# Upsampling in a group-norm, resample and scan kernel: inputs on both halves of TensorE's rows, two products side by side

**Profiler page.** The page is one execution under the profiler, slowest core; times in us unless marked ns, Lnnn a source line. Parts: engine busy times, 40 slices in busy tenths (PEclk is TensorE's granted clock), DMA queues, the critical chain, the costliest instruction groups (busy, mean ns, idle before and its releaser), DMA issues.

```text
span 1435.7 us, 45893 instructions; the slowest of 8 cores (1430.2 to 1435.7 us)
## 1 busy us (share of the span) xinstructions
PE 1313.5 (91%) x19992; PEld 927.7 (65%) x19992; DVE 846.7 (59%) x1338; ACT 664.9 (46%) x1506; POOL 433.1 (30%) x665
## 2 busy tenths in 40 slices
PE   5899999998999998889989999999898999888897
PEld 5877863455557865557888778534555578554577
DVE  2512248949962369994453222598698524799654
ACT  2344314446654446654333443144466543566451
POOL 7000000006763126664220000000266540486541
PEclk9999999999999999989989999999999999899999
DMA  5000000001000010020010000000100000100001
GB/s 84 2 1 1 1 1 0 1 1 26 4 3 3 3 24 3 4 46 3 13 34 2 1 1 1 0 0 1 24 4 4 3 2 2 24 4 4 2 3 45
DMA packets 25734, 13.86 MB, mean 10 GB/s; under 512 B 24704, under 2 KB 25280, under 8 KB 25408
## 3 DMA queue, kind: packets, MB, share of 16 engines
q1 hardware_dynamic: 24336, 10.62, 3.7%
q10 hardware_dynamic: 1200, 0.30, 0.2%
HBM read 4.57 MB, written 3.15 MB: 5 GB/s over the span
## 4 chain that ended last, share of the span: by engine, by line
PE 77%; DVE 13%; issue 5%; ACT 2%; DMA 1%; DVEq 1%; ACTq 0%; SPq 0%; PEldq 0%
PE bank L905 9%; PE bank L666 7%; PE bank L654 7%; PE bank L888 5%; PE bank L848 5%; PE bank L813 5%; PE bank L714 4%; PE bank L834 4%; PE bank L740 4%; PE bank L752 4%; DVE arena L1378 4%; PE bank L786 4%; PE bank L634 3%; PE bank L527 3%; DVE r L1458 3%
## 5 line engine op out<-in xcount | busy, mean ns | idle before, releaser
L1206 POOL TENSOR_TENSOR arena<-wsuf,arena 128x96 f32<-128x96 f32 x256 | 125.1, 507 | 398.6 <-ACT wsuf L1082 398.6
L1458 DVE TENSOR_TENSOR r<-a,tri 128x768 f16<-128x768 f16 x256 | 212.4, 831 | 6.7 <-PE bank L813 6.7
L382 POOL TENSOR_TENSOR arena<-arena 128x384 f32<-128x384 f32 x128 | 148.9, 1163 | 132.3 <-ACT arena L1108 117.1
L1108 ACT ACTIVATE arena<-bank 128x384 f32<-128x384 f32 x256 | 126.0, 492 | 132.8 <-PE bank L813 132.3
L1206 POOL TENSOR_TENSOR arena<-ecum,arena 128x96 f32<-128x96 f32 x256 | 116.1, 476 | 126.5 <-PE bank L888 113.8
L813 PE MATMUL bank<-r,after 128*128 128x384 f16 x512 | 128.2, 333 | 27.5 <-DVE r L1458 25.9
L1507 DVE TENSOR_TENSOR arena<-arena,bank 96x512 f32<-96x512 f32 x64 | 63.8, 997 | 142.8 <-PE bank L905 142.8
L905 PE MATMUL bank<-arena 32*32 32x128 f32 x3072 | 139.6, 274 | 1.6 <-ACT arena L1139 1.6
L1043 ACT ACTIVATE arena<-arena 96x256 f32<-96x256 f32 x256 | 136.4, 534 | 2.6 <-DVEq L343 2.6
L1139 ACT ACTIVATE arena<-bank 96x512 f32<-96x512 f32 x128 | 75.6, 594 | 127.7 <-PE bank L888 127.7
L995 ACT ACTIVATE arena<-bank,bias 128x384 f32<-128x384 f32 x144 | 83.3, 581 | 107.6 <-PE bank L654 104.4
(11 more groups left out here) (166 smaller groups left out, 2090.3 us busy)
## 6 DMA issues: line engine op xcount, KB each, us to landing
arena<-dec SPq DMA_DIRECT2D x4, 780.0 KB, 7.3
arena<-in_x SPq DMA_DIRECT2D x2, 1536.0 KB, 12.9
out<-arena SPq DMA_DIRECT2D x8, 384.0 KB, 3.0
cst<-in_consts SPq DMA_DIRECT2D x1, 483.0 KB, 5.7
wbc<-in_wbc SPq DMA_DIRECT2D x1, 192.0 KB, 5.6
arena<-in_W2T ACTq DMA_DIRECT2D x1, 144.0 KB, 8.1
arena<-in_W ACTq DMA_DIRECT2D x1, 144.0 KB, 14.0
w1t<-in_W1T SPq DMA_DIRECT2D x1, 144.0 KB, 14.2
```

What stands on the lines that cost most here:

```text
L382: return eng.tensor_tensor(mk[:, c % WRING].rearrange("p (r t) -> p r t", r=R), ee[:, c % WRING].rearrange("p (r t) -> p r t", r=R), gm3[: ...
L1206: return tt(own_rows(c), rc(weight)[:, c, :].rearrange("p (g r) -> p g r", g=HALF).unsqueeze(3).broadcast_to((128, HALF, RH, N)), tok3[:, ...
L1458: v.tensor_tensor(r16[:, c % 2].rearrange("p k (t r) -> p k t r", r=R), a16[:, :, R * c:R * c + R].unsqueeze(2).broadcast_to((128, 2, Q, R ...
```

**Old kernel.**

- median of 3 runs: 1442.59 us (1440.85 to 1493.52)
- the profiled execution's own time, and its span: 1437.59 us, 1435.7 us
- PE busy in the span: 1313.5 us (91%)
- DVE, ACT, POOL busy: 59%, 46%, 30%
- `up_columns` of image 0, PE line 634: 24.40 to 47.21 us
- `up_rows` of image 0, PE line 642: from 50.12 us, last copy at 67.70 us
- `up_columns` of image 1, PE line 634: 736.56 to 759.73 us
- granted clock around the start of the latter: 0.50 (730 to 738 us), 0.53 (738 to 742), 1.00 after
- granted clock in image 0, 30 to 60 us: 1.00

**Reference program.**

```python
# x: (16, 64, 64, 96)
x = x + L0(gn(x))      # the change acts in here
x = x + L1(gn(x))      # 1x1 conv, 3x3 depthwise conv, SiLU, four-way selective scan, layer norm, 1x1 conv

def L0(x):             # per image and channel
    xu = upsample_fft(x)            # 64 x 64 -> finer grid, band-limited
    h = xu @ W1.T + b1              # 96 -> 384
    h = coef0 + coef1 * h + coef2 * h * h
    h = h @ W2.T + b2               # 384 -> 96
    return lowpass_fft(h)[::2, ::2] # back to 64 x 64
```

**Modification.** x lies on the lower 64 partitions in full, as before, and channels 48 to 95 of it also on the upper 64, by a second load; `up` lies on both halves, in a tensor of its own. In `up_columns` one product takes channel c on the array's rows 0 to 63 and the next one channel 48 + c on the rows 64 to 127; the first writes PSUM partitions 0 to 63, the other partitions 64 to 127 of the same bank. A job is now ten products, and there are ten jobs. Each is copied out in four parts: channels of either half, and of those the fine rows 0 to 47 to the lower and 48 to 95 to the upper partitions. In `up_rows` a fine row h and the row 48 + h are done one after the other, on the two halves of the array's rows, into two banks, and a pair of jobs is given out at once; the copies are as before, twenty jobs. The zeros in the unused rows, and the waits for them, are gone. Statistics come after each of the first seven jobs of the ten.

```diff
@@ -44,7 +44,9 @@
 PERBANK = 5
-NJOB = -(-C // PERBANK)
+CH = C // 2
+GH = GRID // 2
+NJOB = -(-CH // PERBANK)
 NBLK = L // 128
@@ -99,6 +101,7 @@
         assert CONST_N >= 512
+        up2 = sb("up2", GRID)
         w1t = sb("w1t", HID)
@@ -226,10 +229,10 @@
         xs3p = xs.rearrange("p (w c) -> p w c", w=W)
-        st_a3p = st_a.rearrange("p (h c) -> p h c", h=GRID)
+        st_a3p = st_a[:, 0:GH * C].rearrange("p (h c) -> p h c", h=GH)
         z3p = z.rearrange("p (c h) -> p c h", c=C)
         y13p = y1.rearrange("p (w c) -> p w c", w=W)
-        sta3 = st_a[0:W, :].rearrange("p (h c) -> p c h", h=GRID)
+        sta3 = st_a[:, 0:GH * C].rearrange("p (h c) -> p c h", h=GH)
         xu3 = xu[0:C, :].rearrange("p (h w) -> p h w", h=GRID)
...
@@ -324,7 +327,7 @@
         ENGINES = 4
-        JOBS = 2 * NJOB + 12 + 8
+        JOBS = 3 * NJOB + 12 + 8
         NLOAD, ACTLOAD = 21, 3
@@ -423,25 +426,31 @@
             def read(n, j, b):
-                k = min(PERBANK, C - j * PERBANK)
-                evacuate(n, sta3[:, j * PERBANK:j * PERBANK + k, :], b[0:W, 0:k * GRID].rearrange("p (c h) -> p c h", c=k))
+                k = min(PERBANK, CH - j * PERBANK)
+                for g in range(2):
+                    for hh in range(2):
+                        c0 = CH * g + j * PERBANK
+                        evacuate(n, sta3[W * hh:W * hh + W, c0:c0 + k, :],
+                                 b[W * g:W * g + W, 0:k * GRID].rearrange("p (c h) -> p c h", c=k)[:, :, GH * hh:GH * hh + GH], g + hh == 2)
             jobs(0, NJOB, mine, read, after)
 
         def up_rows(mine, evacuate, after={}):
             def read(n, j, b):
-                k = min(PERBANK, GRID - j * PERBANK)
-                evacuate(n, xu3[:, j * PERBANK:j * PERBANK + k, :], b[0:C, 0:k * GRID].rearrange("p (h w) -> p h w", h=k))
-            jobs(NJOB, NJOB, mine, read, after)
+                i, hh = divmod(j, 2)
+                k = min(PERBANK, GH - i * PERBANK)
+                h0 = GH * hh + i * PERBANK
+                evacuate(n, xu3[:, h0:h0 + k, :], b[0:C, 0:k * GRID].rearrange("p (h w) -> p h w", h=k), True)
+            jobs(NJOB, 2 * NJOB, mine, read, after)
 
         def down_rows(mine, evacuate):
             def read(n, j, b):
-                evacuate(n, y13[:, 8 * j:8 * j + 8, :], b[0:GRID, 0:8 * W].rearrange("p (c w) -> p c w", c=8))
-            jobs(2 * NJOB, 12, mine, read)
+                evacuate(n, y13[:, 8 * j:8 * j + 8, :], b[0:GRID, 0:8 * W].rearrange("p (c w) -> p c w", c=8), True)
+            jobs(3 * NJOB, 12, mine, read)
 
         def down_columns(img, dve, v, stats):
 
             for j in range(8):
-                n = 2 * NJOB + 12 + j
+                n = 3 * NJOB + 12 + j
                 dve.wait_ge(job_ready, img * JOBS + (n + 1))
@@ -464,9 +473,13 @@
             def load_x(n):
-                sp.dma_start(xs3, a["x"][n].rearrange("b h w c -> (b h) w c")).then_inc(x_in, 16)
+                x = a["x"][n].rearrange("b h w c -> (b h) w c")
+                sp.dma_start(xs3, x).then_inc(x_in, 16)
+                sp.dma_start(xs3p[H:2 * H, :, CH:C], x[:, :, CH:C]).then_inc(x2_in, 16)
 
             sp.dma_start(cst[:, :], a["consts"]).then_inc(const_in, 16)
+            for r in range(2):
+                sp.dma_start(up2[W * r:W * r + W, :], a["consts"][0:W, CONST_AT["up"][0]:CONST_AT["up"][1]]).then_inc(const_in, 16)
             load_x(slice(0, 1))
...
@@ -628,20 +641,41 @@
                 apart(pe)
-                if img == 0:
-                    pe.wait_ge(xs_padded, 1)
-                    apart(pe)
-                resample(C, PERBANK, lambda b, k, c: mm(
-                    b[0:W, k * GRID:(k + 1) * GRID], xs3p[:, :, c], K["up"], start=True, stop=True))
+                pe.wait_ge(x2_in, img * 16 + 16)
+                for j in range(NJOB):
+                    n = job[0]
+                    if n >= NBANK:
+                        drained(n - NBANK)
+                        apart(pe)
+                    b = bank[2 + n % NBANK]
+                    for k, c in enumerate(range(j * PERBANK, min(CH, (j + 1) * PERBANK))):
+                        for g in range(2):
+                            half = slice(W * g, W * g + W)
+                            i = mm(b[half, k * GRID:(k + 1) * GRID], xs3p[half, :, CH * g + c], up2[half, :],
+                                   start=True, stop=True, skip_group_check=True)
+                    i.then_inc(job_ready, 1)
+                    job[0] += 1
                 all_drained()
                 if img == 0:
                     fold()
 
-                pe.wait_ge(st_padded, img + 1)
                 apart(pe)
-                resample(GRID, PERBANK, lambda b, k, h: mm(
-                    b[0:C, k * GRID:(k + 1) * GRID], st_a3p[:, h, :], K["up"], start=True, stop=True),
-                    before={9: lambda: group_means(0), 17: lambda: shifts(0, shift_hidden)})
+                for j in range(NJOB):
+                    if j == 2:
+                        group_means(0)
+                    if j == 6:
+                        shifts(0, shift_hidden)
+                    n = job[0]
+                    for hh in range(2):
+                        drained(n + hh - NBANK)
+                    apart(pe)
+                    for k, h in enumerate(range(j * PERBANK, min(GH, (j + 1) * PERBANK))):
+                        for hh in range(2):
+                            half = slice(W * hh, W * hh + W)
+                            i = mm(bank[2 + (n + hh) % NBANK][0:C, k * GRID:(k + 1) * GRID], st_a3p[half, h, :], up2[half, :],
+                                   start=True, stop=True, skip_group_check=True)
+                    i.then_inc(job_ready, 2)
+                    job[0] += 2
                 all_drained()
@@ -969,9 +1003,11 @@
 
-                def evacuate(n, dst, src):
+                def evacuate(n, dst, src, last):
                     act.wait_ge(job_ready, img * JOBS + (n + 1))
-                    ac(dst, src, ACT.Copy).then_inc(job_act, 1)
+                    i = ac(dst, src, ACT.Copy)
+                    if last:
+                        i.then_inc(job_act, 1)
 
@@ -983,7 +1019,7 @@
                     exp_a()
-                up_rows(0, evacuate, {11: lambda: norm(0)})
+                up_rows(0, evacuate, {7: lambda: norm(0)})
                 ph.end()
@@ -1172,13 +1208,11 @@
 
-            nc.gpsimd.memset(xs[W:128, :], 0.0).then_inc(xs_padded, 1)
             for img in range(images):
-                apart(pool)
-                nc.gpsimd.memset(st_a[W:128 if img == 0 else C, :], 0.0).then_inc(st_padded, 1)
                 if img == 0:
 
-                    pool.wait_ge(st_padded, 1)
+                    nc.gpsimd.memset(xs3p[C:128, :, 0:CH], 0.0)
+                    nc.gpsimd.memset(st_a[C:128, GH * C:], 0.0)
                     nc.gpsimd.memset(arena[C:128, xu_at:QUIET], 0.0)
@@ -1238,8 +1272,6 @@
 
-                apart(pool)
-                nc.gpsimd.memset(xs[W:C, :], 0.0)
                 ph.end()
@@ -1290,9 +1322,11 @@
 
-                def evacuate(n, dst, src):
+                def evacuate(n, dst, src, last):
                     dve.wait_ge(job_ready, img * JOBS + (n + 1))
-                    v.tensor_copy(dst, src).then_inc(job_dve, 1)
+                    i = v.tensor_copy(dst, src)
+                    if last:
+                        i.then_inc(job_dve, 1)
 
@@ -1337,17 +1371,18 @@
                 dve.wait_ge(tr_dve, img * 4 + 4)
-                after = {2 * j + 1: (lambda j=j: stats(j)) for j in range(7)}
+                after = {j: (lambda j=j: stats(j)) for j in range(7)}
                 if img == 0:
 
-                    for k, j in enumerate((NJOB - 6, NJOB - 4, NJOB - 2, NJOB - 1)):
-                        after[j] = (lambda k=k: scale_weights(k))
+                    for k in range(KH + 1):
+                        j = NJOB - 1 - KH + k
+                        after[j] = lambda k=k, first=after.get(j): (first and first(), scale_weights(k))
                 up_columns(1, evacuate, after)
                 i = stats(7)
                 moments(i)
                 if img == 0:
                     keep_fold()
-                up_rows(1, evacuate, {10: lambda: variance(0), 14: scale_w1, 18: bias_layer0})
+                up_rows(1, evacuate, {6: lambda: variance(0), 10: scale_w1, 14: bias_layer0})
                 if img == 0:
                     layer1_constants()
                 ph.end()

```

More of the change, by code:

```diff
@@ L276, in y_bank @@
             return bank[6 + q % 2][0:C, :].rearrange("p (g c t) -> p g c t", g=HALF, c=YB)
-        loads, const_in, x_in, u_free, stored = sem("loads"), sem("const_in"), sem("x_in"), sem("u_free"), sem("stored")
+        loads, const_in, x_in, x2_in, u_free, stored = (sem(n) for n in ("loads", "const_in", "x_in", "x2_in", "u_free", "stored"))
         waited = sem("waited")
@@ L284, in build @@
         dve_own, act_own, pool_own = sem("dve_own"), sem("act_own"), sem("pool_own")
```

(4 more changed lines are left out.)

**Outcome.** Change in run time: -1.2%.

| | before | changed |
|---|---|---|
| device time, median | 1444.05 us (4 runs) | 1425.59 us (1422.45 to 1430.59, 4 runs) |
| ratio, 95% interval | | 0.9883 (0.984 to 0.9926) |
| the profiled execution's own time | 1437.59 us | 1423.90 us |
| its slowest span | 1435.7 us | 1422.1 us |

The kernel is 1.2% faster: 17 to 18.5 us where 24 to 25 were forecast.

The account below looks back on a forecast made before the run. TensorE was taken as the limit where the change acts, some 80 of 1442 us. Savings of 28 us, less 2 to 3 for late x and 1 for clock, left 24 to 25: 1418 us, 8 in 10 within 1408 to 1431.

Parts of the forecast that it names:

- The halves overlap almost fully, 11.5 and 8.5 us on TensorE: Columns and rows stages: two 64-row products side by side would cut TensorE's time to 11.5 and 8.5 us.
- The columns then hang on VectorE: Columns stage: VectorE's job copies, 1.9 to 2.2 us each, and seven statistics of 0.65 us would set its length.
- Columns 15 to 16 us, 17 to 18 in image 0, so 8 and 6 us saved: Columns stage: five jobs, seven statistics and the start make 15 to 16 us, 2 more in image 0 for scaling weights.
- Rows 10 to 11 us, 7 saved in each image: Rows stage: twenty job copies as before, VectorE ten at 0.65 us, plus the group norm's chain; 7 us saved per image.
- x lands late, 2 to 3 us lost: Start of the kernel: x's second copy lands 8 to 10 us after x, transposes hide 7, so 2 to 3 lost.
- The clock, at 0.50 as the columns of image 1 begin, may stay there through the pauses and cost their rows; I count 1: Image 1: TensorE pausing for copies may keep the clock at 0.50, costing the rows up to 7 us; 1 counted.
- The rival, no overlap and 1450 us: Both stages: halves don't overlap, TensorE keeps its 80 us, late x and colder clock add 8; no separate chance given.

**Why the prediction was right about the sign and the range, and 7 us too high about the gain.**

The main cause of the measured gain: two 64-row products on different halves of TensorE's rows run at once. TensorE's columns stage fell from 22.8 to 12.0 us, 119 to 62 ns a pass (a pass is one of the two records that a product leaves in the trace), and a rows pass from 87 to 45 ns at a granted clock of 1.00. With the same products ordered so that five of one half come before five of the other, the kernel took 1453.5 us and lost the whole gain. With 64-row products one after the other on the lower half alone it took 1496.6 us, and at a clock of 0.50 their columns pass took 161 ns, as the 128-row pass of the kernel before does at that clock: fewer rows alone gain nothing. What kept the gain at 17 to 18.5 us is what stands behind the products: VectorE's copies and statistics end the columns stage, and the pause that TensorE makes for them brings its clock down to 0.50.

Point by point:

- "The halves overlap almost fully, 11.5 and 8.5 us on TensorE": right. 12.0 us was measured for the columns and, where the clock held, 10.0 for the rows, the group norm's small products between them included. "TensorE: Matmul & The Clock Gate" of the Trainium skill, in Part 3 on packing small matmuls, has several small products run concurrently in the same array, and in "Why this matters for your kernels" a single product of 32 rows take as long as one of 128. The trace agrees with the first by 62 against 119 ns, and with the second for 64 rows by 161 ns against 161, both at a clock of 0.50.
- "The columns then hang on VectorE": right. With VectorE's seven statistics among the copies cut from 0.64 us to about 0.12 each, the stage shortened by 3.2 us in both images.
- "Columns 15 to 16 us, 17 to 18 in image 0, so 8 and 6 us saved": this step failed, by size. Measured were 18.8 us in image 1 and 20.7 in image 0 up to the fold (the 20 passes that multiply the scaled weights together before the rows of image 0); with the fold the stage gave back 5.6 and 2.2 us. The sum mis-sized three of its terms: VectorE's first job was ready only 3.5 us after the first product; a job of four copies took 2.3 us, since each of 240 elements costs 0.57 us, more than half of the 0.97 us of 480, and four follow each other with no overlap; and the fold, which the sum left out, took 3.3 us at half clock in place of 1.7. It counted one term too high: six and not seven statistics lay behind the first job.
- "Rows 10 to 11 us, 7 saved in each image": nearly right, 6.2 and 5.9 us saved, with 11.8 and 11.6 us on TensorE. What lacks is clock: with TensorE kept busy through the pause by products that nothing reads, the stage took 10.0 us on TensorE in every core and both images, and 1.7 and 1.6 us less up to the hidden layer.
- "x lands late, 2 to 3 us lost": wrong. The second load of 768 KB landed 4 to 5 us after the first and 3 us before the transposes were done. The pace was taken from a row of packets over the first 45 us; worked out from it, 4096 packets at 4786 in 14.8 us are 12.7 us and not the 8 to 10 named, and neither is what happened.
- "The clock, at 0.50 as the columns of image 1 begin, may stay there through the pauses and cost their rows; I count 1": right that the pause costs clock, wrong on the path and short in size. The clock did not stay down: it rose to 1.00 within the columns and fell again in the one long pause behind them. Both images pay, 3.1 us in image 0 and 1.5 in image 1, measured by filling the pause with products that nothing reads.
- The rival, no overlap and 1450 us: not what happened. With five products of one half before five of the other the kernel comes near it, at 1453.5 us, but by another way: some overlap is left, 84 ns a columns pass at a clock of 1.00 for most of the stage, and the rows run at 0.50 for most of theirs.

The two stages gave back 20.0 us in the profiled runs and the device time 17 to 18.5. The stretch from image 0's hidden layer to image 1's first transpose is 2.8 us longer in the changed kernel (657.0 against 654.2, medians of the cores). About 1 us of it, by an estimate, is the hidden layer of image 0 starting at half clock for longer: in core 5 5.3 us of it pass at 0.50, where the kernel before has 3.4. The rest was not traced: cores of one and the same run differ there by 5 us or more. With the rows stage alone changed, 13.5 us came off these stages and 3 to 10 off the device time, so a part of such a gain is lost on the way to the end, and where was not settled.

**What to carry to other kernels.**

Products of 64 rows can share the array, if neighbours in program order lie on different row halves; here they also wrote different partitions (columns) or different banks (rows), and no run tried it without. The order of the two loops decides it, both by overlap and by how soon a clock at 0.50 comes back. Before sizing the gain, add up the copies behind the products, each short copy at its own measured time: once TensorE runs in half the time, that chain ends the stage. And look at what TensorE's new pause does to the granted clock of the next stage; here filling it was worth 4.6 us of these stages, though the spread of the runs doesn't show whether the device time kept them.

**What the runs showed of the hardware.**

- The granted clock can stay at 0.50 through 24 us in which TensorE is busy without a gap (64-row products, five of one half and then five of the other; in three of 16 stages it came back after some 12 us) and through 31 us of single 64-row products; and where such work was entered at 1.00, after a pause of TensorE of 1.0 to 1.7 us, it fell to 0.50 within 1.6 us in 7 of 16 stages and stayed there for most or all of them. The same products with the halves alternating brought it back 2.4 to 6.0 us into the stage in every core and both images. To the kernel before, feeding its products all 128 rows, the upper 64 of them zeros, was thus worth 3.7%, some 53 us: with the same products on 64 rows and nothing else changed it took 1496.6 us. "TensorE: Matmul & The Clock Gate" of the Trainium skill says in Part 1 that the throttled state is the default and activity releases it; here not every gapless stretch did.
- The clock column can read 1.00 where the engine runs at half speed: 192 passes of single 64-row products took 31.0 us in image 0 under 1.00 and in image 1 under 0.50. It does so in the kernel before too: in core 3 the first 26 passes of the columns of image 0 took 4.0 us, 154 ns each, and the next 160 took 17.6 us, 110 ns each, all under 1.00. The Trainium skill's "TensorE: Matmul & The Clock Gate" warns in "Seeing it yourself" that recorded clock events have been unreliable; the durations of a known group of products, here the fold's first six passes with 0.72 or 1.25 us, are the check.
- A VectorE copy of 64 x 240 elements with a strided write takes 0.57 us where 64 x 480 take 0.97, and ScalarE's take as long.
